# Graph layer and expert layer: 750 of 1250 nodes of the first dense layer computed inside the edge loop, folds in groups

**Trace summary.** The page is one execution under the profiler, slowest core; times in us unless marked ns, Lnnn a source line. Parts: engine busy times, 40 slices in busy tenths (PEclk is TensorE's granted clock), DMA queues, the critical chain, the costliest instruction groups (busy, mean ns, idle before and its releaser), DMA issues.

```text
span 667.2 us, 12185 instructions
## 1 busy us (share of the span) xinstructions
PE 550.2 (82%) x3989; PEld 342.1 (51%) x3989; DVE 422.6 (63%) x1042; ACT 351.0 (53%) x708; POOL 304.5 (46%) x248
## 2 busy tenths in 40 slices
PE   3579989988889998878999996660269999999990
PEld 2333333333333333334555554550159999999990
DVE  7555766675556885646637943968667667666530
ACT  3544665665556775645629504451006666667750
POOL 3377788777788787720000000000054555555531
PEclk9976998999859999987999998785559999999996
DMA  9679798887978888734513000690026999994422
GB/s 240 175 190 216 191 214 210 207 210 196 209 196 204 202 216 207 196 85 151 183 47 126 1 1 1 216 316 28 1 58 201 280 294 275 272 300 84 61 34 29
DMA packets 75249, 108.78 MB, mean 163 GB/s; under 512 B 32121, under 2 KB 36785, under 8 KB 75209
## 3 DMA queue, kind: packets, MB, share of 16 engines
q0 software_dynamic: 43712, 53.95, 34.3%
q1 hardware_dynamic: 31392, 54.14, 26.9%
q10 hardware_dynamic: 104, 0.17, 0.1%
HBM read 95.25 MB, written 12.79 MB: 162 GB/s over the span
## 4 chain that ended last, share of the span: by engine, by line
PE 60%; POOL 14%; issue 11%; DVE 8%; ACT 2%; DMA 2%; DVEq 0%; another core or an unknown queue 0%; ACTq 0%; POOLq 0%
PE bank L1281 20%; PE bank L1438 11%; PE bank L1235 8%; POOL big L449 7%; POOL pair L449 7%; PE bank L1249 4%; PE bank L1251 3%; PE bank L1297 3%; PE bank L1464 2%; PE bank L1428 1%; PE bank L1419 1%; PE bank L1213 1%; PE bank L1244 1%; DVE stats L773 1%; DMA big<-node_rows,edge_home 1%
## 5 line engine op out<-in xcount | busy, mean ns | idle before, releaser
L573 ACT ACTIVATE big<-bank 125x512 f32<-125x512 f32 x170 | 99.9, 596 | 97.9 <-DVE bank L911 42.8
L459 POOL DMA_INDIRECT big<-token_rows,idx x32 | 37.4, 1169 | 234.0 <-DVE idx L1123 228.1
L449 POOL DMA_INDIRECT big<-node_rows,edge_home x90 | 111.2, 1235 | 47.9 <-issue 47.3
L1235 PE MATMUL bank<-big,edge_home 125*64 125x256 f32 x700 | 122.7, 434 | 5.2 <-DVE aggT L890 3.6
L449 POOL DMA_INDIRECT pair<-node_rows,edge_home x80 | 99.4, 1242 | 24.4 <-issue 24.1
L1281 PE MATMUL bank<-big,pair 128*128 128x156 f16 (+2 forms) x1056 | 106.4, 259 | 0.1
L1281 PEld LDWEIGHTS bank<-big,pair 128*128 128x128 f16 x1056 | 80.9, 97 | 23.4 <-DVE big L1142 0.3
L911 DVE SCALAR_TENSOR_TENSOR bank<-big,bank 125x512 f32<-125x512 f32 x90 | 62.6, 700 | 40.2 <-PE bank L1251 26.5
L1249 PE MATMUL bank<-edge_home 128*125 128x512 f16 x170 | 74.8, 440 | 4.7 <-issue 4.7
L1235 PEld LDWEIGHTS bank<-big,edge_home 125*64 125x64 f32 x700 | 37.2, 143 | 80.5 <-issue 72.6
L911 DVE SCALAR_TENSOR_TENSOR bank<-pair,bank 125x512 f32<-125x512 f32 x80 | 55.1, 696 | 29.4 <-PE bank L1251 23.2
(11 more groups left out here) (219 smaller groups left out, 914.0 us busy)
## 6 DMA issues: line engine op xcount, KB each, us to landing
raw<-in_L_ffn_w SPq DMA_DIRECT2D x12, 1024.0 KB
edge_home<-in_L_ffn_w SPq DMA_DIRECT2D x6, 1024.0 KB
pair<-in_L_ffn_w SPq DMA_DIRECT2D x6, 1024.0 KB
pair<-in_edge_attr SPq DMA_DIRECT2D x36, 140.0 KB
raw<-in_L_gnn_W SPq DMA_DIRECT2D x16, 256.0 KB
xs_home<-in_L_ffn_w SPq DMA_DIRECT2D x4, 1024.0 KB
aggT<-in_L_ffn_w SPq DMA_DIRECT2D x4, 1024.0 KB
xs_home<-in_x SPq DMA_DIRECT2D x5, 448.0 KB
```

What stands on the lines that cost most here:

```text
L449: pool.indirect_dma_start(row(i % RING, j), None, node_rows, bass.IndirectOffsetOnAxis(src_i[:, i, j:j + 1], 0)).then_inc(row_in[i % RING] ...
L459: pool.indirect_dma_start(xg[e % XR][:, a, :], None, token_rows, bass.IndirectOffsetOnAxis(idx[:, e, a:a + 1], 0)).then_inc(xg_in[e % XR], 16)
L573: act.activation(msg[:, b * J + j, :], bank[j][0:P, :], ACT.Relu).then_inc(msg_ready, 1)
L1235: last = pe.matmul(bank[6 + b][a * WIN:(a + 1) * WIN, 0:H // 2], onehot[b][:, j, :], msg[:, b * J + j, a * (H // 2):(a + 1) * (H // 2)], s ...
```

**Starting point.**

| | us |
|---|---|
| median of 3 runs | 666.13 (666.12 to 667.91) |
| the profiled execution | 669.05, its span 667.2 |
| edge loop on TensorE | about 52 to 300 |
| first dense layer on TensorE | 303.7 to about 357 |
| second dense layer on TensorE | to 408.3 |
| experts | about 490 to 667 |

**Reference program.**

```python
msg = relu(layernorm(x)[src] + edge_attr @ W_e + b_e)      # one row per edge
aggr = segment_sum(msg, dst, num_segments=N)
h = (1.0 + eps) * layernorm(x) + aggr
h = silu(_bn(h @ W1 + b1, g1, beta1))                      # mean and variance over the nodes
h = h @ W2 + b2
x = x + silu(_bn(h, g2, beta2))
x = x + expert_ffn(layernorm(x))                           # 16 experts, 2 * N / 16 tokens each
```

**Modification.**

- The loop is written out in full on every engine; before, four steps were written out and repeated.
- TensorE's order in a step: instead of one edge product and one fold in turn, products and folds stand in groups, and three of a step's five folds are its own (before, all five were of the step before).
- In steps 10 to 33, TensorE computes one block of the first layer: 128 columns by 250 nodes, 12 matmuls, 8 blocks for each of three groups of 250 nodes (0 to 749). ScalarE takes it from the other half of the fold's PSUM bank, VectorE computes its statistics. Every eighth step splits 250 nodes of `aggT` into float16 parts.
- W1 is loaded ahead of the loop and split in steps 4 to 7; W2 is loaded behind the loop. Where the blocks lie, the rows of x are overwritten and loaded again behind the first layer, and the weights of experts 0 and 1 are loaded later.
- Behind the loop the first layer has nodes 750 to 1249 left, 500 columns a matmul. The chunks of the second layer are 375, 375 and 500 nodes (before 418, 418, 414).
- The count that sends a graph through further passes of the loop also covers graphs whose edges reach a node group too late.

```diff
-    CH = [(0, 418), (418, 418), (836, 414)]
+    CH = [(0, 375), (375, 375), (750, 500)]
+    ZC = 250
+    ZPARTS = 3
+    ZSTEPS = 8
+    ZHEAD = SB - ZPARTS * ZSTEPS
-    SOON = 6
+    SOON = 5
...
# TensorE
-            def step(w, g, b, place):
-
-                n = w * SB + (g * 2 + b)
-                pe.wait_ge(edge_cp, n + 1)
-                for j in range(J):
-                    pe.wait_ge(msg_ready, n * J + j + 1)
-                    edge_product(j, b)
-                    if j == 0:
-                        pe.wait_ge(acc_done, n + 1)
-                    fold(j, 1 - b)
-                    if j == 0:
-                        edge_transposes(n + 1, 1 - b)
-                    if j == 1:
-                        turn_sum(n, b)
+            def part_product(w, q, b):
+                c, f = divmod(q, F1)
+                if f == 0:
+                    pe.wait_ge(W1_lo, w * HK + HK)
+                    pe.wait_ge(part_lo, w * ZPARTS + (c + 1))
+                pe.wait_ge(part_sb, w * (ZPARTS * F1) + (q + 1))
+                product(bank[6 + b][:, H // 2:H // 2 + ZC], HK, lambda i, k: W1_16[:, i, k, f * 128:(f + 1) * 128],
+                        lambda j, k: part16[:, j, k, :]).then_inc(part_ps, 1)
+
+            def step(w, i):
+
+                n, b = w * SB + i, i % 2
+                pe.wait_ge(edge_cp, n + 1)
+                edge_product(0, b)
+                edge_product(1, b)
+                pe.wait_ge(msg_ready, n * J + J)
+                fold(3, 1 - b)
+                fold(4, 1 - b)
+                pe.wait_ge(acc_done, n + 1)
+                if i >= ZHEAD:
+                    part_product(w, i - ZHEAD, b)
+                edge_product(2, b)
+                edge_product(3, b)
+                edge_transposes(n + 1, 1 - b)
+                pe.wait_ge(msg_ready, n * J + J + 2)
+                fold(0, b)
+                fold(1, b)
+                turn_sum(n, 1 - b)
+                edge_product(4, b)
+                pe.wait_ge(msg_ready, n * J + J + 3)
+                fold(2, b)
...
# ScalarE
+            def part_high(w, c):
+                act.wait_ge(acc_done, w * SB + (c * ZSTEPS + ZHEAD))
+                act.activation(part16[:, 0, :, :], aggT[:, :, c * ZC:(c + 1) * ZC], ACT.Copy).then_inc(part_hi, 1)
+
+            def part_copy(w, q, b):
+                c, f = divmod(q, F1)
+                act.wait_ge(part_ps, w * (ZPARTS * F1) + (q + 1))
+                act.activation(z1_parts[f][:, c * ZC:(c + 1) * ZC], bank[6 + b][:, H // 2:H // 2 + ZC], ACT.Identity,
+                               scale=1.0 / W_SCALE, bias=b1c[:, f:f + 1]).then_inc(part_sb, 1)
+
+            def step(w, i):
+                n, b = w * SB + i, i % 2
+                to, landed = edges_landed(w, i + 2)
                 for j in range(J):
+                    if j == 1:
+                        if i >= ZHEAD:
+                            part_copy(w, i - ZHEAD, b)
+                        sum_copy(n, 1 - b)
+                    if j == 2:
+                        act.wait_ge(edge_tr, n + 3)
+                        edge_columns(1 - b)
+                        c, u = divmod(i + 1 - ZHEAD, ZSTEPS)
+                        if u == 0 and 0 <= c < ZPARTS:
+                            part_high(w, c)
...
+                    if j == 4 and ZHEAD - 2 - HK <= i < ZHEAD - 2:
+                        if i == ZHEAD - 2 - HK:
+                            act.wait_ge(w1_in, 16 * HK)
+                        W1_high(i - (ZHEAD - 2 - HK))
...
# VectorE
+            def part_low(w, c):
+                dve.wait_ge(part_hi, w * ZPARTS + (c + 1))
+                dve.tensor_tensor(part16[:, 1, :, :], aggT[:, :, c * ZC:(c + 1) * ZC], part16[:, 0, :, :],
+                                  ALU.subtract).then_inc(part_lo, 1)
+
+            def part_statistics(w, q):
+                c, f = divmod(q, F1)
+                dve.wait_ge(part_sb, w * (ZPARTS * F1) + (q + 3))
+                dve.bn_stats(st1[:, f, c, :], z1_parts[f][:, c * ZC:(c + 1) * ZC])
...
+                for j in range(J):
+                    c, u = divmod(i + 1 - ZHEAD, ZSTEPS)
+                    if j == 4 and u == 0 and 0 <= c < ZPARTS:
+                        part_low(w, c)
                     dve.wait_ge(edge_ps, n * J + j + 1)
...
+                dve.wait_ge(sum_turned, n + 2)
+                dve.wait_ge(acc_done, n + 1)
+                accumulate(n, 1 - b).then_inc(acc_done, 1)
+                dve.wait_ge(edge_hi, n + 3)
+                dve.tensor_tensor(edge_hl[b][:, :, 1, :], edge[edges_landed(w, i + 2)[0]],
+                                  edge_hl[b][:, :, 0, :], ALU.subtract).then_inc(edge_lo, 1)
+                if i >= ZHEAD:
+                    part_statistics(w, i - ZHEAD)
+                if ZHEAD - 2 - HK <= i < ZHEAD - 2:
+                    W1_low(w, i - (ZHEAD - 2 - HK))
...
# TensorE, behind the loop
+            n0, nn = CH[2]
+            for k in range(HK):
+                pe.wait_ge(h_hi, k + 1)
+                for f in range(F1):
+                    pe.matmul(bank[f][:, 0:nn], W1_16[:, 0, k, f * 128:(f + 1) * 128], h16[:, 0, k, :],
+                              start=(k == 0), stop=False, skip_group_check=True)
+            pe.wait_ge(h_lo, 1)
+            for f in range(F1):
+                for i, j in ((1, 0), (0, 1)):
+                    for k in range(HK):
+                        last = pe.matmul(bank[f][:, 0:nn], W1_16[:, i, k, f * 128:(f + 1) * 128], h16[:, j, k, :],
+                                         start=False, stop=(j == 1 and k == HK - 1), skip_group_check=True)
+                last.then_inc(z1_ps, 1)
```

More of the change, by code:

```diff
@@ L55, in gnn_ffn_kernel @@
     assert EX * LANES == 128 and BITS % DIGIT == 0
-    assert NT * P == N and SB * P * J == E and SB % 4 == 2 and EX % 2 == 0
+    assert NT * P == N and SB * P * J == E and SB % 2 == 0 and EX % 2 == 0
     x_t = x.rearrange("(t p) h -> p t h", p=P)
@@ L203, in gnn_ffn_kernel @@
         gat_high = [sb(f"gat_high{b}", [KH, 2], F32) for b in range(2)]
-        silu = [aggT[:, i, 0:CH[0][1]] for i in range(HK)]
-        z1_order = [(0, f) for f in range(F1)] + [(c, f) for f in range(F1) for c in (1, 2)]
+        silu = [aggT[:, i, 0:CH[2][1]] for i in range(HK)]
         half = 2 * J * H
@@ L242, in gnn_ffn_kernel, with z1_of @@
         assert 2 * HK * H <= min(edge_words, NT * H, HK * NPAD)
-        h16 = rows_z2[:, 0:HK * N].bitcast(F16).rearrange("p (w k n) -> p w k n", w=2, k=HK)
+        h16 = pair16[0][:].rearrange("p w a h -> p (w a h)")[:, 0:2 * HK * CH[2][1]].rearrange(
+            "p (w k n) -> p w k n", w=2, k=HK)
+        part16 = rows_z2[:, HK * H2:HK * H2 + HK * ZC].bitcast(F16).rearrange("p (w k n) -> p w k n", w=2, k=HK)
+        z1_parts = [xs_home[:, f * ZPARTS * ZC:(f + 1) * ZPARTS * ZC] for f in range(6)]
+        z1_parts += [raw[1][:].rearrange("p a w -> p (a w)")[:, f * ZPARTS * ZC:(f + 1) * ZPARTS * ZC] for f in range(F1 - 6)]
+        def z1_of(f, n0, nn):
+            return z1_parts[f][:, n0:n0 + nn] if n0 < ZPARTS * ZC else z1T[:, f, n0:n0 + nn]
         def h1_16(f, n0, nn):
@@ L385, in reload @@
                 load_expert(e, 1)
-            sp.wait_ge(W1_lo, HK)
-            for m in range(2):
-                load_expert(0, m)
+            sp.wait_ge(row_used, n_pass * (SB * J) + CREDIT)
+            for h in range(F1):
+                sp.dma_start(W2_raw[:, h * H:(h + 1) * H], W2_t[:, h, :]).then_inc(w2_in, 16)
             sp.wait_ge(agg_ready, 1)
@@ L394, in _ @@
             for m in range(2):
-                load_expert(1, m)
-            sp.wait_ge(z1_ps, 3 * F1)
+                load_expert(0, m)
+            sp.wait_ge(z1_ps, F1)
             for m in range(2):
                 load_expert(3, m)
+            sp.wait_ge(h1_ready, 2 * F1)
+            for g in range(NT // XG):
+                for r0, r1 in SPRAY:
+                    sp.dma_start(xs[r0:r1, g * XG:(g + 1) * XG, :],
+                                 x_t[r0:r1, g * XG:(g + 1) * XG, :]).then_inc(x_in[g], 16)
+            for m in range(2):
+                load_expert(1, m)
             for g in range(NT // XG):
@@ L573, in step, with add_bias_1, W2_high @@
                     act.activation(msg[:, b * J + j, :], bank[j][0:P, :], ACT.Relu).then_inc(msg_ready, 1)
+            act.wait_ge(vec_ps, 3)
             run_steps(act, n_pass, SB, step)
[L576 to L587, removed]
+            sum_copy(n_pass * SB, 1)
+            def add_bias_1(f):
+                n0, nn = CH[2]
+                act.wait_ge(z1_ps, f + 1)
+                act.activation(z1T[:, f, n0:n0 + nn], bank[f][:, 0:nn], ACT.Identity,
                                scale=1.0 / W_SCALE, bias=b1c[:, f:f + 1]).then_inc(z1_sb, 1)
+            def W2_high(f):
+                act.activation(W2_16[:, 0, f, :], W2_raw[:, f * H:(f + 1) * H], ACT.Copy,
+                               scale=W_SCALE).then_inc(W2_hi, 1)
             def bn1_deviations(i):
@@ L599, in silu_1 @@
```

(107 more changed lines are left out.)

177 lines of the change are left out of this document (62 added, 115 removed).

**Effect.** New time over old: 0.9646, so faster.

The changed kernel takes 642.12 us (median of 4, 640.78 to 645.98) against 666.12 us before on the same chip: a ratio of 0.9646, 95% interval 0.9622 to 0.9669, 24 us less. The profiled execution is the slowest of the four (645.98 us, span 644.2). The same kernel run again beside an experiment gave 643.08 us against 667.42 (0.9655, interval 0.9621 to 0.9688), and its profiled span was 640.4 us. Ratios compare fast executions only; one execution of the run with the statistics moved (648.01 us) counts as slow and is left out of its ratio.

The account below looks back on a forecast made before the run. The prediction took GpSimd's gathers to pace the edge loop, with TensorE time to spare for part of the first dense layer. Its terms, -31 + 7 + 2 - 1 = -23 us, gave 643 us, range 632 to 657.

Parts of the forecast that it names:

- The layer behind the loop: First dense layer behind the edge loop: 750 of 1250 nodes leave it, 31 to 32 us less.
- a gap before the second layer: Behind the loop: the normalisation's terms follow the short first layer at once, an estimated 2 us of gap.
- Pricing by columns: First layer behind the loop: 96 matmuls of 500 columns at 0.212 us are 20.3 us, with the start 22.
- The loop's sum: Edge loop: 0.3 us more a step, 7 us in all, and 1 us won in the loop's end.
- The step that failed: Edge loop: GpSimd's gathers pace it at 7.73 us a step; TensorE with the added block needs 7.54 us.
- a small charge for waits: Edge loop: relus, additions of rows and the new block's copy delay TensorE, 0.3 us a step added.
- The allowance of 7 us: Edge loop: total added for waits between TensorE's groups, at 0.3 us a step.
- TensorE's undisturbed step of 6.27 us: Edge loop before the change: TensorE's step without a break, leaving about 1.4 us to spare a step.
- Folds in groups: Edge loop on TensorE: grouped folds save a few tenths in changes between float32 and float16 matmuls.
- The rival: Edge loop: engines wait for one another, steps of 9.1 us instead of 7.7 add 34 us, 669 us; chance of slower 0.08.

**Why the prediction was right, and where it was not.**

**The time.** Forecast 643 us in a range of 632 to 657; measured 642.12, ratio 0.9646 (0.9622 to 0.9669). The main cause is the work taken out of the stage behind the loop: the first dense layer there fell from 53.4 to 23.1 us, since TensorE has nothing else to do in that stage and its columns fell from 1250 to 500 for each of 96 pairs of operands. The loop took the rest for 3.1 to 4.5 us: with 11 of a block's 12 matmuls left out, TensorE's busy time in a short step fell from 7.1 to 5.9 us and the steps did not shorten on average (7.88 us, against 7.69 with the whole block), and the kernel took 651.8 us, no less than the changed kernel.

**The layer behind the loop.** The forecast was 31 us less, and 2 us back for a gap before the second layer. Measured: 30.3 us less, gap included (30.6 in a second execution); the gap before the second layer was 0.9 us, and the first 32 of the 96 matmuls took 8.6 us where their columns give 6.8. Pricing by columns held: 40 matmuls of 500 columns took 8.48 us, 0.212 us each, as forecast from 0.176 us for 417 columns.

**The loop's sum.** Forecast: 7 us more in the steps, 1 us won at the end, 6 in all. The layer behind the loop starts 4.5 us later (3.1 in the second execution). Both parts were sized too small. The last addition of rows is 8.6 us later (302.61 against 294.01 us): 2.5 us had arisen ahead of the first block (fifth addition of the tenth step at 118.34 against 115.87 us), 6.1 in the 24 steps behind it, which are 7.68 us each against 7.42 before. From the last addition to the layer it is 5.6 us instead of 9.7: the end of the loop won 4.1 us, not 1, since only two folds and one turned sum are left there, before five folds and two turned sums.

**The step that failed: what paces the loop.** The prediction had the gathers go on pacing the loop at 7.7 us a step, with TensorE's 7.5 us just under them and a small charge for waits. With four of five gathers a step the changed kernel took 0.9635 of the kernel before, the same as with five, and its steps were 7.77 us, while GpSimd waited 42.7 us for VectorE. The same edit took the kernel before from 668.6 to 638.4 us (one execution), with 14 steps in a row of 6.27 us. So the gathers did pace the loop before, and they do not pace its last 24 steps any longer: these take 7.69 us on average, and still 7.8 to 7.9 us when a fifth of the gathers or most of the block is left out or VectorE's statistics are moved into its idle time. That the engines of the new order hold one another up is read from their waits; no run singles out the chain. The allowance of 7 us is near the 6.1 us that the 24 steps cost, but it was put on top of the wrong floor. That the new pace lies so near the gathers' 7.7 us is luck, and the two mis-sized parts of the loop's sum, 8.6 for 7 and 4.1 for 1, partly cancel.

**Where the room came from.** The prediction took TensorE's undisturbed step of 6.27 us and added the block. It did not ask what the loop's clock was. From 120 to 300 us the granted clock was 0.93 in the kernel before and 1.00 in the changed kernel, and TensorE's busy time rose only from 160.6 to 166.6 us, though 24 blocks of about 1.3 us, some 30 us in all, were added. One step of the kernel before (from one addition to `aggT`, the sum over the edges, to the next, 192.09 to 203.47 us) kept TensorE busy for all of its 11.38 us at a clock of 0.50. So part of what looks like busy time before was the same work at the lower clock, and part was saved by the grouping (next paragraph; 24 times 0.4 us, by estimate 10 us). What raised the clock is not separated: it was 0.99 with most of the block left out, and 0.99 in the kernel before with four of five gathers.

**Folds in groups.** The forecast that groups of edge products and of folds save TensorE a few tenths of a step fits: at full clock its busy time in a step is 7.05 to 7.20 us, where the step before plus the block, 6.27 + 1.27, is 7.54. A loop with the block and with each product followed by one fold, as before, has 7.51 to 7.53 us in its shortest steps, so a saving of 0.3 to 0.5 us a step is measured. But the groups also bring the waits for the relu (16.2 us from 75 to 285 us). The loop without groups took 658.19 us, ratio 0.984 (0.980 to 0.987): 11 of its 23 steps were a quiet 7.52 us, but in the others TensorE stopped, for up to about 2 us at a time, or ran in part at the lower clock (five of them); the mean was 8.40 us. That form had waits of its own, 4.5 us of them for the copy of the window's sum ahead of the block, so how much time grouping alone gives is not settled.

**The rival.** Slower overall needed steps of 9.1 us. Single steps reached 8.8 us where `aggT` is split for the next blocks (8.47 and 8.80 us), but their mean stayed at 7.69.

**What stays open.** What makes a step 7.7 us on average. Short steps are 7.2 to 7.3 us; taking work from TensorE alone gave 7.15, moving VectorE's statistics into its idle time alone 7.22, both at once 6.96 at best, and no time was won by any of them. Steps of over 8 us, which lift the mean, were found in every variant of the changed kernel. The very longest of three variants had a lower granted clock (9.10 us at 0.81, 10.19 at 0.93, 11.99 at 0.86). But all 23 steps of the changed kernel had 1.00, its long ones too, so the clock is not the cause there, and no run here says what is, the splits of `aggT` aside.

That work of two regimes with different busy engines can be laid over each other is also what the Trainium skill says, in Perfetto Trace Analysis, under Optimization Strategy: performance may be improved by interleaving such regimes. The trace agrees, with 24 us.

**What to carry to other kernels.**

A stage that is bound by one engine is worth moving into a loop that is bound by another: price what leaves by its columns, and look for the room in the loop in the engine's idle time, in busy time at the lower clock and in the order of its work, once its own waits are counted. When the order in the loop changes too, do not reuse the old pacer: ask which engine the new order makes wait, and test it by taking a fifth of the old pacer's work away, in both kernels. An edit that takes work from one engine and wins nothing says that the work was covered, not that the engine has room for more.

**What the hardware did that was not expected.**

- A short stop of TensorE in the middle of a busy loop could cost more than the stop. In the loop with one fold behind each product, 2.14 us of idle time were followed by about 6 us in which a fold took 1.12 us instead of 0.65 and a block 2.65 instead of 1.48, 1.7 to 1.8 times as long (the two levels of the clock are 1.2 and 2.4 GHz); the granted clock was 0.83 and 0.85 of full speed in the two stretches of 20 us from 200 us, where the changed kernel had 1.00. Not every such stop did it: with the block reduced to one matmul and the statistics moved, folds ran at their full speed (1.08 us for two) behind a stop of 1.92 us, and at 1.95 us for two only some time after a second stop, of 2.50 us.
- The same kernel, executed twice, had a granted clock of 0.50 and of 0.72 in ten microseconds at the start of the experts, and one group of 16 matmuls there took 4.00 and 2.23 us. It made 1.8 us of difference with no difference in the work.
- Matmuls of 500 columns in an unbroken stream cost 0.212 us each. The Trainium skill (TensorE: Matmul & The Clock Gate, Back-to-back issue gap) has about 131 ns as the sustained spacing for 512 columns, and N/2.4 + 2.5 ns, which is 211 ns here, for a single one. The trace agrees with the second figure for a stream too, and the measurement decides.
